# A two-layer gated cross-attention kernel: the query weights multiplied into the keys, and x's second batch sent from SyncE's queue behind the first weights

## The chip, the cores and the metric

The kernel runs on all 8 NeuronCores of one Trainium2 chip, in one launch, with no traffic between the cores. The metric is the device time in microseconds (us) of the slowest core. Five engines work side by side in a core: PE (TensorE, matrix products), DVE (VectorE), ACT (ScalarE), POOL (GpSimd) and SP (SyncE, here only a source of DMAs). Each runs its own list of instructions in order and waits on semaphores for the others.

## The reference, cut to what matters

x is 4 batches of 512 rows of 128 numbers, the context 4 batches of 32 rows. Two layers follow each other, each an attention of x over the context and an expert network, both scaled by a tanh of a gate and added to x.

```python
x = x + tanh(g_xattn[0]) * L0_xattn(layernorm(x), ctx, ctx, mask1, ...)   # 16 heads of 8, softmax over 32 keys
x = x + tanh(g_ffn[0]) * L0_ffn(layernorm(x), ...)        # 8 experts, each takes its best 256 of all 2048 rows
x = x + tanh(g_xattn[1]) * L1_xattn(ctx, layernorm(x), mask2, ...)
x = x + tanh(g_ffn[1]) * L1_ffn(layernorm(x), ...)        # 16 routed experts, top 4 per row, 2 shared
# in an attention
q = n @ Wq.T + bq;  k = ctx @ Wk.T + bk;  v = ctx @ Wv.T + bv      # n is the normalised x
scores = einsum('bhqd,bhkd->bhqk', q, k) / sqrt(8)
```

## The kernel before, in words

**What a core does.** Since layer 0's experts choose rows from all 2048, every core computes layer 0's attention and routing for all four batches (its own first), and everything behind the choice only for its own 256 rows. The products need float32 accuracy: an operand is split into a rounded part (`_hi`) and the rest (`_lo`), and three fast products hi·hi, lo·hi, hi·lo are summed.

**What sets the order.** `ORDER` is a table with one list per engine. An entry `NAME:a:b` is a stage, and each engine issues its share of the stages in the order of its own list. The stages the text speaks of, b being the batch and a the layer or a part:
- `K`: keys from the context (PE, L723). `V`: values. `LN:a:b`: PE turns the normalised x (L717) and ACT copies it to `XT` (L550); a is 0 ahead of layer 0's attention, 1 ahead of its router, 2 and 3 the same for layer 1.
- `Q:a:b`: PE makes the queries from `XT` (L743, bank 1), ACT writes `Q_hi` with the bias (L559), DVE `Q_lo` (L1076).
- `KS` (DVE) and `KP` (POOL): the keys are split and spread over a block diagonal of 16 heads x 32 keys, `K_hi` and `K_lo` (L380 to L387), 512 columns for each batch.
- `SM:j:b`: scores of tile j once more for the row maxima (PE L757, L758; DVE L1086 reads them, L1094, L1095 write `nm`). `NT`: maxima turned (PE L768, DVE L1101). `ST`: scores proper, transposed, four groups of 128 columns (PE L782 to L788), each followed by ACT's exponential to `PT` (L572). `PV`: attend (L806, L810), ACT's inverse sums (L583, L585). `WG`: DVE weighs (L1109). `O`: projection (L822, L825; bank 1), DVE adds to `X` (L1119).
- `LS`: statistics on DVE (L1060, L1063) and `rstd` on ACT (L614, L616) or on POOL (L451, L452), whichever list has it. `LA`: DVE normalises (L398).
- `R0`, `RP`, `TT`, `TU`, `CN`, `RK`, `P1`, `C1`, `P2`, `C2`, `H1`, `H2`, `SE`: routing of layer 0 and the choice of the rows by counting ranks (`CN` is one count, on ACT L657 or on DVE L1298; `RK` on DVE begins at L1307). `UP0`, `DN`, `BD`: layer 0's experts. `M0`, `M1`: masks to rows on DVE (L1216).
- `R1`, `GA`, `TG`: layer 1's router, gates (DVE, last L1193) and their turning. `UP1`: hidden of layer 1 (PE L947 to L949, ACT's Gelu L690), nine chunks of 128 in three parts, each chunk in its own half of a bank. `SG`: gates spread (PE L956), times hidden on DVE (L1203). `DN1`: down products (L973). `FA`: final add (L1208).
- `KW:n:m`: n idle products on PE (L915), which nobody reads.

**Banks.** The eight PSUM banks are used in turn, bank 0 for all that is turned, bank 1 for `K`, `Q`, `O`, `R0`, `R1`, banks 2 and 3 for `SM` and `SG`, 4 and 5 for `ST`, `UP0` and `UP1`. A stage that fills a bank first waits until its last content was read (`may_fill`).

**Loads.** ACT's queue sends x's batches 0 and 1; SyncE's queue sends the first part of the packed weights `W` (`EARLY`), a mask, the values' weights (`QUERY`), more mask parts, x's batches 2 and 3, the large rest (`LATE`), then the experts' weights.

## Time and profile before

| | us |
|---|---|
| median of 3 runs | 141.25 (141.01 to 142.58) |
| the profiled execution | 140.5 |
| its slowest core's span (core 4), from first to last instruction | 138.3 |
| spans of the 8 cores | 134.1 to 138.3 |
| PE busy | 108.9 of 138.3 (79%) |
| DVE busy | 86.9 (63%) |
| ACT busy | 57.2 (41%) |
| POOL busy | 30.3 (22%) |

All times below are those of core 4 in the profiled execution, from the start of its span. About 2.2 us of the execution's own time lie outside the span. Records of PE overlap: a product's record lasts longer than the distance to the next one's start, so busy time is not work at full speed.

### The profile page before, as it was taken

The page shows a single profiled execution, that of the slowest core. Times are in us where ns is not written, and L with a number is a line of the kernel's source. Part 1 is how long each engine was busy: PE and PEld are TensorE (multiplying, and loading weights), DVE is VectorE, ACT ScalarE, POOL GpSimd, SP SyncE. Part 2 cuts the span into 40 slices and gives each one's busy share as a digit, 9 for nine tenths or more (in the row PEclk, how much of TensorE's full clock was granted, in tenths as well). Part 3 has the DMA queues.
Part 4 walks back from the last instruction along what each step waited for, and adds up shares of the span by engine and source line. Part 5 has one row for each costly group of instructions (what it writes and reads, how often), then busy time and mean ns, then how long its engine had stood idle before and what let it go on. Part 6 is the DMA issues. An engine that isn't in the chain of part 4 may idle for free. (4 is left out here: it accounts for less than half of the span.)

```text
span 138.3 us, 1889 instructions; the slowest of 8 cores (134.1 to 138.3 us)
## 1 busy us (share of the span) xinstructions
PE 108.9 (79%) x587; PEld 70.9 (51%) x587; DVE 86.9 (63%) x300; ACT 57.2 (41%) x123; POOL 30.3 (22%) x51
## 2 busy tenths in 40 slices
PE   0209778897698988689999998989696992399992
PEld 0107343453464564355389557968453451267681
DVE  5259999928537969997486753968771604362441
ACT  3320421064164283986898653305432042154400
POOL 4200069897991000047003000000000000200000
PEclk9999999999999999959999999999999599555999
DMA  4899995959000000000000000000000000000001
GB/s 37 238 219 315 333 263 144 273 125 285 14 0 0 0 0 5 2 0 0 2 0 5 0 0 0 0 0 0 0 5 0 0 0 2 0 0 0 0 5 38
DMA packets 7576, 7.98 MB, mean 58 GB/s; under 512 B 486, under 2 KB 6862, under 8 KB 7439
## 3 DMA queue, kind: packets, MB, share of 16 engines
q1 hardware_dynamic: 5839, 6.05, 16.7%
q0 software_dynamic: 672, 1.29, 3.6%
q10 hardware_dynamic: 1056, 0.52, 1.4%
q8 instruction: 5, 0.08, 0.3%
q14 instruction: 4, 0.03, 0.1%
HBM read 7.73 MB, written 0.13 MB: 57 GB/s over the span
## 5 line engine op out<-in xcount | busy, mean ns | idle before, releaser
L451 POOL TENSOR_SCALAR vare<-mv 128x4 f32<-128x4 f32 (+1 forms) x6 | 1.4, 234 | 82.1 <-DVE mv L1063 82.1
L572 ACT ACTIVATE PT<-bank 128x512 f32<-128x512 f32 (+1 forms) x20 | 11.1, 556 | 16.7 <-PE bank L788 11.3
L1086 DVE TENSOR_REDUCE mx<-bank 128x16 f32<-128x512 f32 x18 | 12.1, 684 | 6.8 <-PE bank L758 6.6
L550 ACT ACTIVATE XT<-bank 128x512 f32<-128x512 f32 (+1 forms) x10 | 5.5, 553 | 18.9 <-PE bank L717 16.0
L861 PE MATMUL bank<-wdn,MID 128*128 128x256 f32 (+1 forms) x48 | 11.5, 385 | 0.0
L782 PE MATMUL bank<-Q_hi,K_hi 128*128 128x512 f32 (+1 forms) x20 | 11.2, 558 | 0.4 <-ACT MID L592 0.4
L757 PE MATMUL bank<-K_hi,Q_hi 128*128 128x512 f32 x18 | 9.2, 529 | 2.4 <-ACT Q_hi L559 1.3
L915 PE MATMUL bank<-idle 128*128 128x512 bf16 x34 | 10.9, 461 | 0.0
L1060 DVE BATCH_NORM_STATS2 stats<-X 128x6 f32<-128x128 f32 x36 | 7.9, 279 | 2.9 <-DMA X<-in_x 2.6
L861 PEld LDWEIGHTS bank<-wdn,MID 128*128 128x128 f32 (+1 forms) x48 | 8.7, 190 | 1.8 <-issue 0.8
L398 DVE TENSOR_SCALAR XN<-X,mv,rstd 128x128 f32<-128x128 f32 x24 | 6.7, 339 | 4.3 <-POOL rstd L452 2.1
L717 PE MATMUL bank<-W,XN 128*128 128x128 f32 x24 | 5.0, 321 | 4.8 <-DVE XN L398 3.9
L1109 DVE TENSOR_TENSOR AT<-bank,AT 128x512 f32<-128x512 f32 (+1 forms) x5 | 3.2, 638 | 8.4 <-ACT AT L585 8.4
L784 PE MATMUL bank<-Q_lo,K_hi 128*128 128x512 f32 (+1 forms) x20 | 8.0, 401 | 0.0
L783 PE MATMUL bank<-Q_hi,K_lo 128*128 128x512 f32 (+1 forms) x20 | 8.0, 400 | 0.0
L743 PE MATMUL bank<-XT,W 128*128 128x512 f32 (+1 forms) x10 | 5.0, 582 | 2.9 <-ACT XT L550 2.1
L758 PE MATMUL bank<-W,shift 128*128 128x512 bf16 x18 | 7.3, 404 | 0.0
L717 PEld LDWEIGHTS bank<-W,XN 128*128 128x128 f32 x24 | 3.5, 162 | 6.8 <-issue 5.2
L788 PE MATMUL bank<-shift,W 128*128 128x512 bf16 x16 | 6.5, 406 | 0.0
L538 ACT ACT_TABLE_LOAD x5 | 6.4, 1283 | 0.1
L1203 DVE TENSOR_TENSOR HG<-bank,HG 128x256 f32<-128x256 f32 x8 | 3.1, 421 | 4.9 <-PE bank L956 4.9
L452 POOL TENSOR_TENSOR rstd<-vare,minus_half 128x4 f32<-128x4 f32 (+1 forms) x6 | 5.9, 992 | 0.5
(211 smaller groups left out, 254.7 us busy)
## 6 DMA issues: line engine op xcount, KB each, us to landing
W<-in_weights SPq DMA_DIRECT2D x1, 1171.5 KB, 9.9
wdn<-in_w_down SPq DMA_DIRECT2D x2, 512.0 KB
TAB<-in_w_up SPq DMA_DIRECT2D x1, 682.0 KB, 9.7
...
```

The costliest lines, as they stand in the source:

```text
L398: eng.tensor_scalar(XN[:, n % DEPTH, j, :], X[:, t, :], mv[:, t, 0:1], rstd[:, t:t + 1], ALU.subtract, ALU.mult).then_inc(xn_done[n], 1)
L572: act.activation(PT[:, n % 2, c, 0:s], bank[k][:, 0:s], ACT.Exp).then_inc(read_out[k], 1)
L717: ins = pe.transpose(bank[TP][:, 128 * j:128 * j + 128], XN[:, n % DEPTH, j, :], ident)
L757: pe.matmul(bank[k][:], Q_hi[:, n % DEPTH, t], K_hi[:, at, :], start=True, stop=False)
L758: fill(k)(pe.matmul(bank[k][:], shift[layer][:, b, t], w16("mask_rows"), start=False, stop=True))
L782: pe.matmul(o, K_hi[:, at, r], Q_hi[:, n % DEPTH, 0:s], start=True, stop=False)
L783: pe.matmul(o, K_lo[:, at, r], Q_hi[:, n % DEPTH, 0:s], start=False, stop=False)
L784: pe.matmul(o, K_hi[:, at, r], Q_lo[:, n % DEPTH, 0:s], start=False, stop=False)
L861: ins = pe.matmul(bank[k][:, 2 * D * (g % 2):2 * D * (g % 2) + 2 * D], MID[0:rows_in, NF * g + f, 128 * j:128 * j + 128], wdn[0:rows_in, f ...
L915: pe.matmul(bank[k][:], idle[:, 0:128], idle[:], start=True, stop=True)
L1060: ins = dve.bn_stats(stats[:, t0 + j, :], X[:, t0 + j, :])
L1086: dve.tensor_reduce(mx[:, t0 + j, :], bank[k][:].rearrange("p (h k) -> p h k", h=H), AX_X, ALU.max)\
```

## The change

The scores are `q·k` with `q = Wq n + bq`. The kernel now computes `Wq` times the block of keys once and multiplies the normalised x by that. The bias goes in by adding 1 to each of x's 128 normalised numbers, whose sum is zero, and by adding `(bq - sum of the row of Wq)` to the weights times 128.
- `Q` is gone. `LN:0:b` and `LN:2:0` fill bank 1 instead of bank 0, ACT writes `N_hi` straight from there (L560) and DVE `N_lo` (stage `NL`, L1118). `XT` is written for `LN:1` and `LN:3` alone.
- New stages. `QW` (DVE, three instructions, L1093 to L1095) makes `WQ`. `KP` (DVE, one instruction over 512 columns, L1102) places the keys. `KQ` (PE): four products of 32 rows and 512 columns for layer 0 (L739, banks 0, 7, 4, 5), one of 128 rows for layer 1 (L733, bank 1). For each, ACT writes `K_hi` (L548) and DVE `K_lo` (L1110), 512 columns. `KS` and all of POOL's `KP` are gone.
- x's batch 1 is no longer the second DMA of ACT's queue but the sixth of SyncE's, ahead of the remaining masks.
- `UP1` and `SG` go by pairs of chunks: five Gelus of 512 columns (the last 256) for nine of 256, four DVE products of 512 for eight of 256.
- The table `ORDER` is a new one. One count goes from ACT (9 to 8) to DVE (7 to 8). `LS:1:1` and `LS:3:0` go from POOL to ACT, `LS:1:3` from ACT to POOL. The idle products `KW` stand elsewhere (34 of them before and 34 after).

```diff
+N_OFFSET = 1.0
+KQ_BANKS = [TP, SU, ST0, ST1]
+def ln_bank(a):
+    return TP if a % 2 else PQ
...
             weights_part(MASKING)
-            sp.dma_start(mask0[64:96, S:B * S], mask_t0[:, S:B * S]).then_inc(mask_in[0], 16)
-            for b in range(2, B):
+            for b in range(1, B):
                 t = slice(TB * b, TB * b + TB)
                 sp.dma_start(X[:, t, :], x_dram[:, t, :]).then_inc(x_in[b], 16)
+                if b == 1:
+                    sp.dma_start(mask0[64:96, S:B * S], mask_t0[:, S:B * S]).then_inc(mask_in[0], 16)
...
-            for b in range(2):
-                t = slice(TB * b, TB * b + TB)
-                act.dma_start(X[:, t, :], x_dram[:, t, :]).then_inc(x_in[b], 16)
+            act.dma_start(X[:, 0:TB, :], x_dram[:, 0:TB, :]).then_inc(x_in[0], 16)
...
+                act.activation(keys_of(K_hi, layer, g), key_sums(layer, k), ACT.Copy).then_inc(keys_hi[layer], 1)
...
-                act.activation(Q_hi[:, n % DEPTH, 0:s], bank[PQ][:, 0:s], ACT.Identity,
-                               bias=cols[:, 2 * layer:2 * layer + 1]).then_inc(q_hi_done, 1)
+                act.activation(N_hi[:, n % DEPTH, 0:s], bank[k][:, 0:s], ACT.Copy, bias=N_OFFSET).then_inc(n_hi_done, 1)
...
+            def keys_by_queries(layer):
+
+                is_read(pe, PQ, "K", layer)
+                pe.wait_ge(wq_done[layer], 1)
+                if layer:
+                    may_fill(pe, PQ, "KQ", 1, 0)
+                    fill(PQ)(pe.matmul(bank[PQ][:], WQ[:, 1, :], KP[1][:].rearrange("p h k -> p (h k)"),
+                                       start=True, stop=True))
+                    return
+                for g, k in enumerate(KQ_BANKS):
+                    may_fill(pe, k, "KQ", 0, g)
+                    r = slice(32 * g, 32 * g + 32)
+                    fill(k)(pe.matmul(bank[k][:].rearrange("p (b h k) -> p b h k", b=B, h=HC), WQ[r, 0, :], KP[0][r, :, :].rearrange("p h (b k) -> p b h k", b=B),
+                                      start=True, stop=True, tile_position=(32 * g, 0)))
...
-                is_read(pe, TP, "LN", 2 * layer, b)
-                fill(PQ)(pe.matmul(bank[PQ][:, 0:s], w(f"wq{layer}"), XT[:, b, 0:s], start=True, stop=True))
...
+            def query_weights(layer):
+
+                wq = w(f"wq{layer}")
+                add = wq_add[:, layer:layer + 1]
+                dve.wait_ge(w_in[LATE if layer else EARLY], 16)
+                link(dve.tensor_reduce(wq_sum[:, layer:layer + 1], wq, AX_X, ALU.add))
+                link(dve.tensor_tensor(add, cols[:, 2 * layer:2 * layer + 1], wq_sum[:, layer:layer + 1], ALU.subtract))
+                dve.tensor_scalar(WQ[:, layer, :], wq, float(D), add, ALU.mult, ALU.add).then_inc(wq_done[layer], 1)
...
+            def keys(layer, g):
+
+                k = keys_bank(layer, g)
+                is_full(dve, k, "KQ", layer, g)
+                dve.wait_ge(keys_hi[layer], g + 1)
+                dve.tensor_tensor(keys_of(K_lo, layer, g), key_sums(layer, k), keys_of(K_hi, layer, g).bitcast(F32),
+                                  ALU.subtract).then_inc(read_out[k], 1)
```

What the new table does is seen in the engines' own instructions. First PE, from its start to the first scores for the maxima. `W` there is the packed weights, `KP0` and `WQ` the new operands, `idle` the idle products. Before:

```order
L723 MATMUL bank1<-W 128x128
L734 MATMUL bank6<-W,ctx4 128x128 x4
L915 MATMUL bank3<-idle 128x512 x4
L717 MATMUL bank0<-W,XN 128x128 x4
L743 MATMUL bank1<-XT,W 128x512
```

And now:

```order
L725 MATMUL bank1<-W 128x128
L739 MATMUL bank0<-KP0,WQ 128x512
L739 MATMUL bank7<-KP0,WQ 128x512
L739 MATMUL bank4<-KP0,WQ 128x512
L739 MATMUL bank5<-KP0,WQ 128x512
L751 MATMUL bank6<-W,ctx4 128x128 x4
L718 MATMUL bank1<-W,XN 128x128 x4
```

The four `KQ` products moved in behind `K`, and the turned x is followed by no query product.

Second, DVE from the context's copy on, where `bank2` and `bank3` hold scores for the maxima. Before:

```order
L1060 BN_STATS stats<-X 128x6 x4
L1063 BN_AGGR mv<-stats 128x2 x4
L398 TENSOR_SCALAR XN<-X,mv,rstd 128x128 x4
L1216 TENSOR_SCALAR shift0<-HG 32x512
L380 CAST kcol_hi<-kcol 128x128
L381 TENSOR_TENSOR kcol<-kcol,kcol_hi 128x128
L387 TENSOR_TENSOR K_hi<-W,kcol_hi 128x512
L387 TENSOR_TENSOR K_lo<-W,kcol 128x512
L1223 TENSOR_TENSOR VB0<-bank6,W 128x512
```

And now:

```order
L1102 SCALAR_TENSOR_TENSOR KP0<-bank1,W 128x512
L1093 TENSOR_REDUCE wq_sum<-W 128x1
L1094 TENSOR_TENSOR wq_add<-W,wq_sum 128x1
L1095 TENSOR_SCALAR WQ<-W,wq_add 128x128
L1077 BN_STATS stats<-X 128x6 x4
L1080 BN_AGGR mv<-stats 128x2 x4
L1259 TENSOR_SCALAR shift0<-HG 32x512
L412 TENSOR_SCALAR XN<-X,mv,rstd 128x128 x4
L1077 BN_STATS stats<-X 128x6 x4
L1080 BN_AGGR mv<-stats 128x2 x4
L1259 TENSOR_SCALAR shift0<-HG 32x512
L1110 TENSOR_TENSOR K_lo<-bank0,K_hi 128x4x128
```

The key work stands ahead of the first statistics, batch 0 is normalised before batch 1's statistics, and the statistics of batches 2 and 3 went behind batch 0's maxima.

Third, PE from layer 1's projection to its hidden. Before:

```order
L822 MATMUL bank1<-bias_rows,one_rows 128x256
L825 MATMUL bank1<-W,AT 128x128 x2
L717 MATMUL bank0<-W,XN 128x128 x2
L833 MATMUL bank1<-W,XT 128x16 x2
L915 MATMUL bank5<-idle 128x512 x4
L947 MATMUL bank4<-XT_hi,wup1_hi 128x256
```

And now:

```order
L929 MATMUL bank4<-idle 128x512 x4
L836 MATMUL bank1<-bias_rows,one_rows 128x256
L839 MATMUL bank1<-W,AT 128x128 x2
L929 MATMUL bank3<-idle 128x512 x4
L929 MATMUL bank2<-idle 128x512 x3
L718 MATMUL bank0<-W,XN 128x128 x2
L847 MATMUL bank1<-W,XT 128x16 x2
L961 MATMUL bank4<-XT_hi,wup1_hi 128x256
```

The idle products between the router and the hidden are gone, and eleven stand ahead of the turned x, seven of them behind the projection.

## Rows read from the trace of the kernel before

**Rows 1.** The page's slices, 40 of 3.46 us: PE's granted clock in tenths.
```profile
PEclk9999999999999999959999999999999599555999
```

**Rows 2.** Windows: start:end, length, busy us (and instructions) of PE, PEld, DVE, ACT, POOL, then granted clock, DMA share, GB/s.
```profile
18.12:27.60 9.48, 7.41 (x33) 3.95 (x32) 8.90 (x26) 1.29 (x2) 8.33 (x13) 1.00 0.83 219
27.60:38.00 10.40, 8.26 (x52) 4.73 (x51) 6.05 (x17) 4.56 (x8) 9.24 (x13) 1.00 0.53 142
...
58.00:68.00 10.00, 9.62 (x48) 5.30 (x48) 7.74 (x32) 7.33 (x18) 4.05 (x5) 0.83 0.01 2
...
117.00:123.00 6.00, 3.09 (x11) 1.99 (x11) 2.84 (x13) 1.30 (x3) 0.95 (x2) 0.50 0.00 0
```

**Rows 3.** Timeline to 38 us: start, us, engine, line, operation, count, [idle before <- releaser].
```profile
5.54 0.43 DVE L1381 COPY ctx<-W 128x512 f32<-128x512 f32 x1 [1.57 <-DMA W<-in_weights]
...
7.15 0.88 DVE L1060 BATCH_NORM_STATS2 stats<-X 128x6 f32<-128x128 f32 x4 [1.18 <-DMA X<-in_x]
...
9.86 0.87 DVE L1060 BATCH_NORM_STATS2 stats<-X 128x6 f32<-128x128 f32 x4 [1.42 <-DMA X<-in_x]
...
11.06 1.08 DVE L398 TENSOR_SCALAR XN<-X,mv,rstd 128x128 f32<-128x128 f32 x4
...
19.48 0.69 DVE L1086 TENSOR_REDUCE mx<-bank 128x16 f32<-128x512 f32 x1
...
26.33 0.40 DVE L1101 COPY shift<-bank 32x512 bf16<-32x512 bf16 x1
...
37.31 1.12 PE L743 MATMUL bank<-XT,W 128*128 128x512 f32 x2 [0.78 <-DVE X L1119]
```

**Rows 4.** Groups by line and form: count, busy us, mean ns of one, idle before it.
```profile
L550 ACT ACTIVATE XT<-bank 128x512 f32<-128x512 f32 x8 | 4.8, 595 | 12.7 <-PE bank L717 9.9 <-PE bank L702 2.8
...
L1076 DVE SCALAR_TENSOR_TENSOR Q_lo<-bank,W,Q_hi 128x512 fp32r<-128x512 f32 x4 | 2.9, 737 | 0.7 <-ACT Q_hi L559 0.7
```

**Rows 5.** Timeline, the ranks and the third batch's weighing.
```profile
66.87 0.18 DVE L1307 TENSOR_TENSOR rank<-ranks,W 128x16 f32<-128x16 f32 x1 [0.94 <-ACT unread_a L657]
...
68.93 0.69 DVE L1109 TENSOR_TENSOR AT<-bank,AT 128x512 f32<-128x512 f32 x1 [0.76 <-ACT AT L585]
```

**Rows 6.** Timeline, from the choice to layer 1's queries.
```profile
98.68 0.28 DVE L1216 TENSOR_SCALAR shift<-mask 32x256 bf16<-32x256 int32 x1
...
104.28 0.38 ACT L550 ACTIVATE XT<-bank 128x256 f32<-128x256 f32 x1 [1.12 <-PE bank L717]
...
105.52 0.47 ACT L559 ACTIVATE Q_hi<-bank,W 128x256 fp32r<-128x256 f32 x1 [0.85 <-PE bank L743]
```

**Rows 7.** Timeline, two normalisations of layer 1, `rstd` by ACT, then by POOL.
```profile
102.35 0.25 DVE L1063 BATCH_NORM_AGGREGATE mv<-stats 128x2 f32<-128x6 f32 x2
...
103.26 0.60 DVE L398 TENSOR_SCALAR XN<-X,mv,rstd 128x128 f32<-128x128 f32 x2 [0.66 <-DVE mv L1063]
...
117.39 0.25 DVE L1063 BATCH_NORM_AGGREGATE mv<-stats 128x2 f32<-128x6 f32 x2
...
118.85 0.60 DVE L398 TENSOR_SCALAR XN<-X,mv,rstd 128x128 f32<-128x128 f32 x2 [1.21 <-issue]
```

**Rows 8.** The chain that ended last, pieces of it: start, us, what.
```profile
121.58 1.71 PE bank L915 x4
123.28 0.21 PE bank L947
...
127.72 0.12 PE bank L949
...
130.01 0.64 PE bank L973 x4
...
135.46 0.03 issue
```

**Rows 9.** Timeline of the tail, ACT's table for Gelu and DVE's last gate.
```profile
122.31 1.28 ACT L538 ACT_TABLE_LOAD   x1
...
124.84 0.19 DVE L1193 TENSOR_TENSOR g<-gres,g 128x32 bf16<-128x32 f32 x1
```

More of the change, by code:

```diff
@@ L142, in bank_uses @@
         elif name == "LN":
-            use(TP, name, a, b)
+            use(ln_bank(a), name, a, b)
+        elif name == "KQ" and a == 0:
+            for g in range(NC):
+                use(KQ_BANKS[g], name, a, g)
+        elif name == "KQ":
+            use(PQ, name, a, 0)
         elif name == "K":
@@ L183, in bank_uses @@
         elif name == "UP1":
-            for c in thirds(a):
-                use(ST0 + c % 2, name, c)
+            use(ST0 + a % 2, name, a)
         elif name == "SG":
@@ L191, in bank_uses, with chunks_of @@
     return uses
-def thirds(part):
-    return range(CH1 // 3 * part, CH1 // 3 * part + CH1 // 3)
+def chunks_of(pair):
+    return range(2 * pair, min(2 * pair + 2, CH1))
 def spread(ap, axis, n):
@@ L375, in keys_at, with key_groups, keys_of, keys_bank @@
             return B if layer else b
[L377 to L389 removed]
+        def key_groups(layer):
+            return 1 if layer else NC
+        def keys_of(tile, layer, g):
+            if layer:
+                return tile[:, B, :]
+            return tile[:, 0:B, 128 * g:128 * g + 128]
+        def keys_bank(layer, g):
+            return PQ if layer else KQ_BANKS[g]
+        def key_sums(layer, k):
+            return bank[k][:] if layer else bank[k][:].rearrange("p (b h) -> p b h", b=B)
         def normalise_on(eng, a, b):
@@ L393, in normalise_on @@
             if n >= DEPTH:
[L395 removed]
+                before = list(nth_ln)[n - DEPTH]
+                is_full(eng, ln_bank(before[0]), "LN", *before)
             for j in range(ln_tiles(a)):
@@ L682, in _ @@
                     tables("gelu_and_others")
-                    for c in thirds(a):
-                        k = ST0 + c % 2
-                        is_full(act, k, "UP1", c)
-                        if c == 0:
-                            for q in range(B):
-                                act.wait_ge(mask_done[(0, q)], 1)
-                        act.activation(HG[:, c, :], bank[k][:, 0:OWN], ACT.Gelu).then_inc(read_out[k], 1)
+                    k, chunks = ST0 + a % 2, chunks_of(a)
+                    is_full(act, k, "UP1", a)
+                    if a == 0:
+                        for q in range(B):
+                            act.wait_ge(mask_done[(0, q)], 1)
+                    act.activation(HG[:, chunks.start:chunks.stop, :].rearrange("p c s -> p (c s)"),
+                                   bank[k][:, 0:OWN * len(chunks)], ACT.Gelu).then_inc(read_out[k], 1)
         @block.tensor
@@ L756, in scores_for_max @@
                 t = slice(128 * j, 128 * j + 128)
-                pe.matmul(bank[k][:], Q_hi[:, n % DEPTH, t], K_hi[:, at, :], start=True, stop=False)
+                pe.matmul(bank[k][:], N_hi[:, n % DEPTH, t], K_hi[:, at, :], start=True, stop=False)
                 fill(k)(pe.matmul(bank[k][:], shift[layer][:, b, t], w16("mask_rows"),
@@ L781, in scores @@
                     o = bank[k][:, 0:s]
-                    pe.matmul(o, K_hi[:, at, r], Q_hi[:, n % DEPTH, 0:s], start=True, stop=False)
-                    pe.matmul(o, K_lo[:, at, r], Q_hi[:, n % DEPTH, 0:s], start=False, stop=False)
-                    pe.matmul(o, K_hi[:, at, r], Q_lo[:, n % DEPTH, 0:s], start=False, stop=False)
+                    pe.matmul(o, K_hi[:, at, r], N_hi[:, n % DEPTH, 0:s], start=True, stop=False)
+                    pe.matmul(o, K_lo[:, at, r], N_hi[:, n % DEPTH, 0:s], start=False, stop=False)
+                    pe.matmul(o, K_hi[:, at, r], N_lo[:, n % DEPTH, 0:s], start=False, stop=False)
                     if c == 0:
@@ L941, in up1 @@
                     pe.wait_ge(wup1_hi_in, 16)
-                for c in thirds(part):
-                    k = ST0 + c % 2
-                    may_fill(pe, k, "UP1", c)
-                    o = bank[k][:, 0:OWN]
+                k = ST0 + part % 2
+                may_fill(pe, k, "UP1", part)
+                for i, c in enumerate(chunks_of(part)):
+                    o = bank[k][:, OWN * i:OWN * i + OWN]
                     rows_of = slice(128 * c, 128 * c + 128)
```

211 lines of the change are left out of this document (104 added, 107 removed).

## The prediction

> **What bounds the kernel now.** I read the windows first, then the timeline. No engine bounds the whole. From 18.12 to 27.6 us DVE does: it is busy 8.90 of 9.48 us, PE 7.41 [rows 2]. From 58 to 68 us PE is busy 9.62 of 10, DVE 7.74 and ACT 7.33 [rows 2], so three lists lock into each other there. Behind the choice of the rows the work is one chain with little beside it, and there each removed hand-over counts in full. PE's clock is granted at half (1.2 GHz) in one slice near 60 us and in several late ones, a product of 256 columns then taking 0.21 us of the chain for 0.12 at 2.4 GHz [rows 1, 8].
>
> **The front.** DVE copies the context until 5.97, then waits 1.18 us for x's batch 0 at 7.15, and 1.42 us for batch 1 at 9.86. It normalises batch 0 only at 11.06, behind batch 1's statistics, and reads the first scores at 19.48. The first shift stands at 26.33 [rows 3]. New are ahead of batch 0's statistics: one operation over 512 columns from PSUM (0.74, as L1076 [rows 4]) and three small ones (0.9 us together with their hand-overs, an estimate from the 0.43 us of 512 columns and the 0.69 us of a reduction [rows 3]). They start when PE has written the keys, about 6.5, and end at 8.1. The cover for them is the wait for x, so about 1 of their 1.6 us costs something. Then my walk down DVE's new list: statistics 1.2 (9.86 to 11.06 holds them with their aggregation [rows 3]) to 9.3, ACT's `rstd` 0.66 [rows 7], normalising 1.08 to 11.0.
>
> Batch 1 of x now follows five parts on SyncE's queue. All of them and both batches together are the same amount as before, only batch 1 comes last of it and not in the middle, so I put it at 11 us in place of 9.86 (an estimate; 9.86 and 12 are its bounds). DVE isn't ready for it earlier: hidden. What it costs without that cover: up to 1.1 us. The Trainium skill says on the page "DMA: Bandwidth & Descriptors", section "Issuing engines are not separate DMA queues", that queues of different engines run on the same 16 DMA engines and interleave. By that rule the move changes only the sequence of arrivals, x's batch 0 coming no earlier than 7.15; if it came 1 us earlier the sum would be the same, as DVE is with the keys until 8.1.
>
> On: statistics of batch 1 to 12.3, a mask to 12.7, two `K_lo` (0.69 each, as other reads of 512 columns from PSUM [rows 3]) to 14.1, normalising to 15.2, values 1.4 to 16.6, `N_lo` 0.74 [rows 4] to 17.3. PE is ready by then: the four `KQ` products start at 8.2 and take between 0.9 us (side by side) and 3.7 us (one after another, 8 records at half the clock), ACT's fourth `K_hi` (0.6) ends near 13.6, N_hi near 14.3, five idle products 2.1 at half clock. So the first scores are read at 17.3 for 19.48, and behind them six operations of 0.7, `nm` 0.6 and a mask 0.4 lead to the first shift at 22.7 for 26.33: **-3.6 us** there.
>
> **What the middle leaves of it.** DVE pays back. Statistics of batches 2 and 3 (2 x 1.2) stand behind this point now, they stood ahead of it. `QW` for layer 1 is 0.9, `KP` 0.74, `K_lo` 0.69, one more count 0.5: 2.9 us new. If none of the 5.4 hides, the middle ends at -3.6 + 5.4 = **+1.8 us**. If all hides in DVE's idle time, -3.6 stays. A second payback is bank 1: `O:0:0`, `K:1:0`, `LN:0:2` fill it in a row, and `ST:0:1` stands behind them on PE. Where PE waited 0.78 us at 37.31 [rows 3] it now waits for DVE's add 0.69, PE's keys 0.35, DVE's `KP` 0.74 and three hand-overs of 0.1: 2.1 us, 1.3 more. Against these, each query product (two records, 1.12 us long, the next product about 0.5 behind) and each `XT` copy of 0.60 is gone from three batches [rows 3, 4]. Queries of batch 3 gain nothing, for ACT makes them behind three counts, which wait for the rivals on DVE. My walk through the three lists reaches the ranks at 66.0 for 66.87 and the third weighing at 68.1 for 68.93 [rows 5]. I take **-0.8 us**, between +1.8 and -3.6, as it is this far that the stages of all lists were followed. The rest to the choice has the same stages in nearly the same order: 0. `LS:1:3` on POOL costs 0.55 more than on ACT [rows 7], but the statistics stand ahead of a count of 0.7 now.
>
> **Behind the choice.** The mask of layer 1, 0.28 us at 98.68, stood between gate and combination and is now in a wait: **-0.3 us** [rows 6]. From the turned x (104.28) to `Q_hi` (105.52) copy and query product go, 1.24 us, and nothing takes their place: **-1.24 us** [rows 6]. The five idle products for three behind the scores would at half clock end 0.7 us late; I count nothing and keep 0.7 for the range. `rstd` of the last normalisation goes to ACT: from DVE's aggregation end to `XN` it is 1.21 us by POOL (117.64 to 118.85) and 0.66 by ACT (102.60 to 103.26), **-0.55 us** [rows 7]. Its cover is that seven idle products end before the turned x: 1.5 us at full, 3.0 at half clock in a wait of 3; at half the 0.55 is lost.
>
> **The tail.** Four idle products, 1.71 us, lie on the chain between router and hidden, and are gone [rows 8]. So `UP1` starts at 121.6 for 123.28 (before's times throughout). ACT's table is in at 123.59, the gates are at 125.03 in any case [rows 9]. At half clock: pairs of 1.28 us end at 122.9, 124.2 and, the first bank being read at 124.25, 125.5; turned gates 126.2; fourth pair 127.2, spread gates 0.85, fifth 0.64 to 128.7 for the 130.01 of the first down product; from there to the end it was 5.45 us (130.01 to 135.46), of which two spreads, 0.3, now lie ahead: 133.8 for 135.46, **-1.7 us**. At full clock the gates hold it: Gelus 0.6 each from 123.6, DVE's first product of 512 columns at 127.1, end 132.2, **-3.3 us**. The stretch 117 to 123 was wholly at half [rows 2] and PE stays thinly used there, so I take **-2.3**, nearer the first.
>
> **Sum.** -0.8 - 0.3 - 1.24 - 0.55 - 2.3 = -5.2 us on a span of 138.3 and an execution of 140.5. The median of the runs is 0.75 above that execution, and I apply the difference to it: 141.25 - 5.2 = **136.0 us**.
>
> **Rivals.**
> - *The tail runs at full clock.* For: idle products stand in PE's longest late wait. Against: the wait of 1 us before and 1 us behind the turned x stays. Tail -3.3: 135.0 us. The Trainium skill, page "TensorE: Matmul & The Clock Gate", part "The HAM clock gate", says that idleness throttles and activity releases the clock, which speaks for this rival; the half-rate stretch behind thin use in [rows 2] agrees.
> - *The front's gain is kept.* Middle -3.6: 133.2 us. For: DVE is busy only 6.05 of 10.4 us from 27.6 on [rows 2]. Against: bank 1's chain and the counts.
> - *DVE is the bound to the ranks.* Middle +1.8: 138.6 us. For: 94% busy at the front, and 5.4 us are put behind it. Against: it idled in waits for PE.
> - *Slower.* DVE holds PE up so often between 28 and 66 us that the clock falls there. The one such stretch shows the price: granted 0.83 over 10 us is 3.4 us at half, 1.7 us of work [rows 2]. It decides over DVE's +1.8 from the third stretch on: 138.6 + 5.1 = 143.7 us. Against: rows show one stretch [rows 1].
> - *Hardly a change.* DVE's bound with one or two such stretches: 140.3 to 142.0 us.
>
> **How the numbers follow.** Forecast 0.45, full clock 0.20, gain kept 0.09, DVE bound 0.14, hardly a change 0.08, slower 0.04. A measurement of this kernel can tell about 1%, 1.4 us, from no change: faster by more 0.87, within 0.09, slower 0.04. The range leaves out the two last and part of the DVE bound above, and below what a kept gain at full clock would add: 132.8 to 139.7 us.
>
> **What would show it.** First maxima read near 17.3 and first shift near 22.7; PE's wait ahead of `LN:0:2` about 2.1 us; ranks near 66, third weighing near 68; scores of layer 1 straight behind the turned x; 0.66 us from last aggregation to `XN`; `UP1` straight behind the router; clock in the 20 last us. It is wrong if x's batch 1 comes after 12 us, if the ranks come at 66.87 or later, or if the seven idle products run into the turned x.

## The result, and the profile after

The changed kernel takes 137.26 us (median of 4 runs, 136.00 to 139.04) where the kernel before takes 141.13 beside it; the ratio is 0.9665, its 95% interval 0.9595 to 0.9734. Six further runs of the same kernel gave 137.54 against 141.14. So it is faster by 3.6 to 3.9 us; the forecast was 5.2, and the time lies in the range. In some runs single cores show a lower granted clock and the time is a few per cent longer, as in both profiled executions of the changed kernel (139.04 and, in the repeat, 138.73 us); the ratios with intervals are of the other runs alone, and for the kernel before, the changed kernel and the three fastest variants the mean spans below move by 0.2 us at most if those runs are left out.

The profiled execution took 139.04 us. Its cores, first the slowest, one of the fastest, and core 4, which was read before:

```profile
core 0: 137.2 us, clock 0.913
core 1: 130.8 us, clock 0.973
core 4: 132.0 us, clock 0.960
```

The slices of core 0, from the page; they answer to [rows 1]:

```profile
PEclk9999977999757999999999999999968999965589
```

Half clock stands now at two places where it did not stand before, near 20 us and near 36 us. The windows of core 4, the same as [rows 2]:

```profile
18.12:27.60 9.48, 8.50 (x46) 4.06 (x45) 8.67 (x32) 2.39 (x4) 5.75 (x11) 1.00 0.91 220
27.60:38.00 10.40, 4.15 (x26) 3.18 (x23) 8.53 (x20) 1.53 (x3) 4.17 (x4) 0.75 0.39 144
58.00:68.00 10.00, 9.57 (x51) 4.93 (x51) 8.68 (x36) 8.28 (x21) 0.00 (x0) 1.00 0.01 3
117.00:123.00 6.00, 5.89 (x32) 5.21 (x33) 3.56 (x20) 3.38 (x6) 0.00 (x0) 0.72 0.00 0
```

From 27.6 to 38 us the roles have turned: PE fell from 8.26 to 4.15 us of work, DVE rose from 6.05 to 8.53 (2.5 us of it are the stall shown next), and the granted clock fell to 0.75. The late window is at 0.72 for 0.50. The timeline of core 4 to 44 us, which answers to [rows 3]:

```profile
4.25 0.43 DVE L1424 COPY ctx<-W 128x512 f32<-128x512 f32 x1 [0.28 <-DMA W<-in_weights]
5.10 0.75 DVE L1102 SCALAR_TENSOR_TENSOR KP<-bank,W 128x512 f32<-128x512 f32 x1 [0.42 <-PE bank L725]
...
6.48 0.86 DVE L1077 BATCH_NORM_STATS2 stats<-X 128x6 f32<-128x128 f32 x4
...
8.49 1.11 DVE L412 TENSOR_SCALAR XN<-X,mv,rstd 128x128 f32<-128x128 f32 x4 [0.29 <-ACT rstd L616]
...
15.44 1.28 DVE L1128 TENSOR_REDUCE mx<-bank 128x16 f32<-128x512 f32 x2
...
20.97 0.41 DVE L1143 COPY shift<-bank 32x512 bf16<-32x512 bf16 x1
...
29.95 3.06 POOL L508 TENSOR_TENSOR wup_lo<-TAB,wup_hi 128x1364 fp32r<-128x1364 f32 x1 [1.32 <-DMA wup_hi<-in_w_up]
30.26 3.60 DVE L412 TENSOR_SCALAR XN<-X,mv,rstd 128x128 f32<-128x128 f32 x4
...
34.35 0.69 DVE L1161 TENSOR_TENSOR X<-bank,X 128x512 f32<-128x512 f32 x1
35.18 0.60 PE L725 MATMUL bank<-W 128*128 128x32 f32 x2 [3.80 <-DVE X L1161]
36.63 1.12 PE L718 MATMUL bank<-W,XN 128*128 128x128 f32 x4 [0.84 <-DVE KP L1102]
```

The first maxima are read at 15.44 us for 19.48, and the first shift stands at 20.97 for 26.33. Then four normalisations that took 1.11 us at 8.49 take 3.60 at 30.26, beside a 3.06 us subtraction of POOL, and PE waits 3.80 us behind them. The later places, which answer to [rows 5 to 9]:

```profile
65.69 0.18 DVE L1350 TENSOR_TENSOR rank<-ranks,W 128x16 f32<-128x16 f32 x1 [0.68 <-ACT unread_a L655]
...
67.70 0.69 DVE L1151 TENSOR_TENSOR AT<-bank,AT 128x512 f32<-128x512 f32 x1
...
97.81 1.40 ACT L603 ACTIVATE GO<-bank,G 128x128 f32<-128x128 f32 x5 [1.81 <-DVE G L1410]
...
100.56 0.29 DVE L1172 TENSOR_TENSOR X<-bank,X 128x128 f32<-128x128 f32 x1 [0.26 <-PE bank L939]
...
103.41 0.38 ACT L560 ACTIVATE N_hi<-bank 128x256 fp32r<-128x256 f32 x1 [1.12 <-PE bank L718]
...
115.44 0.60 DVE L412 TENSOR_SCALAR XN<-X,mv,rstd 128x128 f32<-128x128 f32 x2 [0.66 <-DVE mv L1080]
...
117.69 0.39 PE L961 MATMUL bank<-XT_hi,wup_hi 128*128 128x256 f32 x1
...
120.85 0.19 DVE L1235 TENSOR_TENSOR g<-gres,g 128x32 bf16<-128x32 f32 x1
...
129.16 0.61 DVE L1251 SCALAR_TENSOR_TENSOR X<-bank,g_tanh,X 128x128 f32<-128x128 f32 x2 [1.77 <-PE bank L990]
```

On core 4 every step from the ranks on is earlier, the last add by 6.3 us (135.48 before). But core 4 was before's slowest core and is now a fast one, so one core flatters the change. From the timelines of all eight cores I therefore took the same places and averaged them, for before over its 8 cores, for the changed kernel over the 16 of its two profiles, and for the two variants that turned out to matter most (their runs follow):

| mean over the cores, us | before | changed | forecast of the step | split later | fastest variant |
|---|---|---|---|---|---|
| first maxima read | 18.87 | 16.25 | | 16.20 | 16.75 |
| first shift | 25.74 | 21.54 (-4.20) | -3.6 | 21.49 | 22.05 |
| from there to DVE's first X add | 10.24 | 12.46 (+2.22) | | 10.88 | 10.88 |
| ranks | 65.82 | 65.75 (-0.07) | -0.8 | 63.67 | 63.44 |
| third weighing to layer 1's `Q_hi` or `N_hi` | 36.99 | 35.76 (-1.23) | -1.54 | 35.80 | 36.33 |
| last `PT` of layer 1 to last `XN` | 6.33 | 5.78 (-0.55) | -0.55 | 5.78 | 5.78 |
| last `XN` to first hidden | 3.87 | 2.25 (-1.62) | } -2.3 | 2.25 | 2.66 |
| first hidden to last X add | 12.34 | 12.80 (+0.46) | } | 11.67 | 10.54 |

The rows are not quite the whole: the ranks to the third weighing give 0.05 us, and layer 1's `N_hi` to its last `PT` another 0.29 (6.56 to 6.27), for which the forecast counted nothing. All together the last add comes 3.4 us earlier in these profiled executions.

The gain up to the first shift falls into three parts in the same means. The first normalising starts at 9.15 us for 10.14 (-1.0), for batch 0 no longer waits for the statistics of batch 1. From there to the first maxima it is 7.10 us for 8.73 (-1.6); the query product and the copy to `XT` ahead of it are gone from this way. From the first maxima to the first shift it is 5.29 for 6.86 (-1.6), DVE having no statistics to make in between. The multiplied weights and the new order were not run apart, so these are places where time went, and not what either would bring alone.

The mean span of a core over all runs is a second, sharper measure than the time, which is that of the slowest of eight: 137.0 us for before (33 runs, 264 spans), 132.8 for the changed kernel (10 runs, 80 spans; 132.6 in the six runs of the repeat, with a standard error of 0.3).

### The profile page after: what moved, and what is told of

It is laid out like the page before. It is cut to its first block and busy times, and to the rows that moved or that the text cites. A ratio compares the mean times of both kernels' runs of the same rounds, so it can differ in the third digit from the quotient of the medians.

```text
span 137.2 us, 1877 instructions; the slowest of 8 cores (130.8 to 137.2 us)
## 1 busy us (share of the span) xinstructions
PE 110.0 (80%) x580; PEld 72.2 (53%) x587; DVE 90.8 (66%) x307; ACT 55.1 (40%) x117; POOL 20.0 (15%) x38
## 3 DMA queue, kind: packets, MB, share of 16 engines
q1 hardware_dynamic: 6367, 6.32, 16.5%
q0 software_dynamic: 672, 1.29, 4.2%
## 5 line engine op out<-in xcount | busy, mean ns | idle before, releaser
L766 PE MATMUL bank<-K_hi,N_hi 128*128 128x512 f32 x18 | 9.7, 551 | 2.8 <-ACT N_hi L560 2.6
L796 PE MATMUL bank<-N_hi,K_hi 128*128 128x512 f32 (+1 forms) x20 | 11.3, 567 | 0.2 <-ACT PT L572 0.2
L875 PE MATMUL bank<-wdn,MID 128*128 128x256 f32 (+1 forms) x48 | 11.5, 385 | 0.0
L929 PE MATMUL bank<-idle 128*128 128x512 bf16 x32 | 8.6, 398 | 1.0 <-ACT MID L592 0.7
L412 DVE TENSOR_SCALAR XN<-X,mv,rstd 128x128 f32<-128x128 f32 x24 | 8.0, 394 | 1.7 <-DVE mv L1080 1.3
L798 PE MATMUL bank<-N_lo,K_hi 128*128 128x512 f32 (+1 forms) x20 | 8.2, 408 | 0.0
L797 PE MATMUL bank<-N_hi,K_lo 128*128 128x512 f32 (+1 forms) x20 | 8.1, 407 | 0.0
L560 ACT ACTIVATE N_hi<-bank 128x512 fp32r<-128x512 f32 (+1 forms) x5 | 2.7, 547 | 12.2 <-PE bank L718 12.2
L766 PEld LDWEIGHTS bank<-K_hi,N_hi 128*128 128x128 f32 x18 | 3.6, 201 | 6.1 <-ACT N_hi L560 3.5
L1110 DVE TENSOR_TENSOR K_lo<-bank,K_hi 128x512 fp32r<-128x512 f32 x5 | 3.3, 685 | 4.9 <-ACT K_hi L548 4.9
L592 ACT ACTIVATE MID<-bank,bup 128x256 f32<-128x256 f32 (+1 forms) x12 | 5.4, 469 | 1.5 <-PE bank L863 1.4
## 6 DMA issues: line engine op xcount, KB each, us to landing
W<-in_weights SPq DMA_DIRECT2D x1, 1171.5 KB, 11.2
wup_hi<-in_w_up POOLq DMA_DIRECT2D x1, 682.0 KB, 10.6
```

Source lines behind the costliest of these rows:

```text
L412: eng.tensor_scalar(XN[:, n % DEPTH, j, :], X[:, t, :], mv[:, t, 0:1], rstd[:, t:t + 1], ALU.subtract, ALU.mult).then_inc(xn_done[n], 1)
L766: pe.matmul(bank[k][:], N_hi[:, n % DEPTH, t], K_hi[:, at, :], start=True, stop=False)
L796: pe.matmul(o, K_hi[:, at, r], N_hi[:, n % DEPTH, 0:s], start=True, stop=False)
L797: pe.matmul(o, K_lo[:, at, r], N_hi[:, n % DEPTH, 0:s], start=False, stop=False)
L798: pe.matmul(o, K_hi[:, at, r], N_lo[:, n % DEPTH, 0:s], start=False, stop=False)
L875: ins = pe.matmul(bank[k][:, 2 * D * (g % 2):2 * D * (g % 2) + 2 * D], MID[0:rows_in, NF * g + f, 128 * j:128 * j + 128], wdn[0:rows_in, f ...
```

## The experiments

**The changed kernel again,** with no edit, to measure the variants against.

> The changed kernel once more, unchanged, as the measure for the variants of it. In its first profile three cores of eight ran the hidden of layer 1 at half clock and took 14.2 us from its first product to the last add, the five others 11.0 to 11.6. Theory A (a core falls into either pattern by the phase of its clock): again some cores of each, the mean span of all cores 133.2 us within 0.5, the time near 136.8. Rival B: that profile was an exception, all cores take 11 to 11.6 us there, and the mean span is 132.5 or less.

137.54 us (135.16 to 139.03), mean span 132.6, a little under the 132.7 to 133.7 of theory A. In the tail it is theory A: five cores of eight took 14.2 us from the first hidden product to the last add, three 11.0 to 11.7. With the first profile it is 8 of 16 cores. The collision of DVE with POOL was not there on every core either: on three cores of eight the four L412 took 1.09 us, on five 2.36 to 3.83, as on seven of eight in the first profile (on the eighth the mask behind them took 3.17 us for 0.42). From the first shift to DVE's first X add it is 10.87 us on the three cores without it and 12.14 to 13.62 on the thirteen others of the two profiles. One of the three, core 3, where the data of the subtraction landed late:

```profile
31.70 1.09 DVE L412 TENSOR_SCALAR XN<-X,mv,rstd 128x128 f32<-128x128 f32 x4
...
32.85 3.33 POOL L508 TENSOR_TENSOR wup_lo<-TAB,wup_hi 128x1364 fp32r<-128x1364 f32 x1 [2.78 <-DMA wup_hi<-in_w_up]
```

**POOL's long subtraction moved behind two `rstd`.**

```diff
     "gpsimd": """
-        OP:4:0 OP:5:0 LS:0:2 OP:1:0 OP:3:0 LS:1:0 LS:0:3 LS:1:2 OP:2:0 LS:1:3""",
+        OP:4:0 OP:5:0 LS:0:2 OP:1:0 LS:1:0 LS:0:3 OP:3:0 LS:1:2 OP:2:0 LS:1:3""",
```

> The changed kernel with one stage of POOL moved: its subtraction over 1364 columns (wup_lo, L508) stands behind the rstd of LS:0:3 and no longer ahead of LS:1:0. Theory A (POOL's long subtraction holds DVE's normalising beside it): the four L412 operations of LA:0:2 take about 1.1 us together and not 3.60, DVE's first X add comes near 32 for 34.35 us, the first product of ST:0:1 near 35 for 37.4, the slices at half clock near 35 us go, and the whole is 0.5 to 1.5 us faster than 136.3. Rival B (the loads that still run then, or the data, make them slow): the four stay near 3.6 us and the time does not move. Rival C (the four go fast, but the middle gives it all back before the ranks): ranks stay at 65.7 us, time 136.3.

135.12 us (133.17 to 135.93) against 141.69; ratio 0.9553 (0.9484 to 0.9622). Mean span 130.6. Timeline of its core 4:

```profile
30.96 1.09 DVE L412 TENSOR_SCALAR XN<-X,mv,rstd 128x128 f32<-128x128 f32 x4
...
32.53 0.69 DVE L1161 TENSOR_TENSOR X<-bank,X 128x512 f32<-128x512 f32 x1
33.37 0.53 PE L725 MATMUL bank<-W 128*128 128x32 f32 x2 [1.29 <-DVE X L1161]
34.74 1.12 PE L718 MATMUL bank<-W,XN 128*128 128x128 f32 x4 [0.84 <-DVE KP L1102]
```

The normalisations take 1.09 or 1.10 us on all eight cores, the X add comes 1.8 us sooner, PE's wait is 1.29 for 3.80. The mean of the ranks moves from 65.75 to 63.67, the mean span from 132.8 to 130.6: the 2 us go through to the end. From the first shift to the X add it is 10.88 us, what the three cores without the collision took in the repeat. Theory A, with two parts wrong: it expected 0.5 to 1.5 us of gain and there are 2, and six of the eight cores still fall to half clock between 33 and 40 us; the waits of 1.29 and 0.84 us remain there.

**x's batch 1 back on ACT's queue,** the rest as changed.

```diff
-            act.dma_start(X[:, 0:TB, :], x_dram[:, 0:TB, :]).then_inc(x_in[0], 16)
+            for b in range(2):
+                t = slice(TB * b, TB * b + TB)
+                act.dma_start(X[:, t, :], x_dram[:, t, :]).then_inc(x_in[b], 16)
```

(and on SyncE's queue the mask first, then batches 2 and 3)

> The changed kernel with x's batch 1 back as the second DMA of ACT's queue and the mask ahead of batch 2, as before. Theory A: it is batch 1 on SyncE's queue that let the first weights land 1.3 us sooner. The context copy comes back to about 5.5 for 4.25 us, the first maxima are read near 16.7 for 15.44, and the middle hides most: 0 to 0.5 us slower than 136.3. Rival B: the whole 1.3 us goes through to the end, 137.6 us. Rival C: the weights land at 4.25 us without the move too, and nothing changes.

138.91 us (136.47 to 140.50), mean span 133.4 for 132.8. The copy of the context, which waits for the first weights, starts at 5.12 us in the mean of the cores, as before (5.13), and at 4.70 in the changed kernel (4.79 and 4.61 in its two profiles); core 4 of this run:

```profile
5.11 0.43 DVE L1425 COPY ctx<-W 128x512 f32<-128x512 f32 x1 [1.14 <-DMA W<-in_weights]
```

So the move brings the weights about 0.4 us forward, the first maxima 0.56 (16.81 for 16.25), and about 0.6 us reach the end, which is no more than two standard errors of that difference. Theory A in kind, with a smaller step: the 1.29 us seen on core 4 was mostly that core, whose copy starts anywhere from 4.13 to 5.54 us in the traces of all the kernels here.

**Layer 1's `K_lo` behind batch 3's normalising.**

```diff
-... LA:1:0 KQ:1:0 LA:0:3 SM:0:2 ...
+... LA:1:0 LA:0:3 KQ:1:0 SM:0:2 ...
```

> The changed kernel with DVE's K_lo of layer 1 (KQ:1:0, L1110) behind the normalising of batch 3 (LA:0:3), where DVE idled 3.55 us for K_hi. Theory A: the four L412 operations of batch 3 move from 44.58 into that idle time at about 40.4 us, DVE's list behind it is 1.1 us ahead, but PE's scores set the ranks: they stay within 0.3 us of 65.7 and the time within 0.4 us of 136.3. Rival B: DVE is what holds the middle, and ranks and end come about 1 us earlier, 135.3 us.

137.71 us, mean span 132.6 for 132.8, ranks 65.60 for 65.75: theory A. DVE's idle 3.55 us ahead of `K_lo` was off the path.

**Four idle products put back between router and hidden,** taken from the seven behind the projection.

```diff
-        O:1:0 KW:4:93 KW:3:82 LN:3:0 R1:0:0 UP1:0:0 ...
+        O:1:0 KW:3:82 LN:3:0 R1:0:0 KW:4:95 UP1:0:0 ...
```

> The changed kernel with four idle products back between layer 1's router and its hidden, and the four taken away from the seven behind the projection. Theory A: they lie on the chain. The hidden starts 0.85 us (full clock) to 1.71 us (half clock) later against the router, and the end comes 1 to 2 us later than 136.3. Rival B: the table of Gelu and the gates hold the tail anyway, so the end moves less than 0.4 us. Rival C: the clock rises earlier for them and the end comes earlier.

137.67 us, mean span 133.0 for 132.8. The hidden does start up to 1.6 us later against the last `XN`, but no core has 14.2 us behind it, all 11.2 to 11.7. From the last `XN` to the end it is 14.98 us in the mean for 15.05. Theory A had the cost, rival C the gain, and they cancel: what the prediction counted as removed cost was the price of the clock. The other traces bear this out. In the six profiles with the changed kernel's tail, its own two and those of four variants, 14 of 48 cores take 14.2 us; in the four with the idle products behind the router none of 32 does.

**The tail's part of the change alone, in the kernel before.**

```diff
-        ... O:1:0 LN:3:0 R1:0:0 KW:4:55 UP1:0:0 ...
+        ... O:1:0 KW:4:93 KW:3:82 LN:3:0 R1:0:0 UP1:0:0 ...
```

(and `LS:3:0` from POOL's list to ACT's)

> The kernel before with the tail's part of the change alone: the four idle products between router and hidden taken away, eleven put ahead of the last turned x, and the last rstd on ACT instead of POOL. The prediction's terms for these are 0.55 and up to 1.7 us. Theory A: rstd to XN 0.66 for 1.21 us, hidden 1.7 us closer behind the router, mean span of the cores 1 to 2 us below the 137.0 of before. Rival B: with single chunks and without the products the clock stays at half in the tail on most cores and gives 1.7 us or more back: mean span 136.5 to 138. Rival C: the gates hold the hidden, and only 0.5 us comes of it.

144.23 us against 141.14; ratio 1.0181 (1.013 to 1.0232): slower, by 1.3 to 2.3%; mean span 139.8 for 137.0. `rstd` gives its 0.55 us and the hidden stands 2.25 us behind the last `XN` for 3.87, but its first product to the last add takes 15.4 to 18.4 us for 12.0 to 12.8. Rival B, and worse than its numbers (136.5 to 138).

**The same with the four idle products kept.**

```diff
-        ... O:1:0 LN:3:0 R1:0:0 KW:4:55 UP1:0:0 ...
+        ... O:1:0 KW:4:93 KW:3:82 LN:3:0 R1:0:0 KW:4:55 UP1:0:0 ...
```

> The kernel before with the tail's part of the change (eleven idle products ahead of the last turned x, the last rstd on ACT), but with the four idle products between router and hidden kept. Theory A (it was their removal that put the whole hidden of single chunks at half clock, 15.4 to 18.4 us from its first product to the last add for 12.0 to 12.9 of before): 12 us or less there, 14.6 to 16 from the last XN, mean span 136 for 137.0 of before and 139.8 without them. Rival B (the eleven ahead do the harm): 15 us or more again, mean span 139 or more.

142.97 us against 141.58; ratio 1.0102 (1.0021 to 1.0183), mean span 137.6 for 137.0, where theory A had 136 and rival B 139 or more. Five cores take 12.2 to 12.5 us, as theory A has it, three take 18.3, as rival B. Windows of one of these three (core 1):

```profile
118.00:121.00 3.00, 1.90 (x12) 1.35 (x10) 2.29 (x16) 2.35 (x5) 0.00 (x0) 1.00 0.00 0
121.00:124.00 3.00, 2.58 (x13) 1.75 (x13) 0.43 (x2) 1.31 (x4) 0.00 (x0) 0.77 0.00 0
124.00:127.00 3.00, 3.00 (x12) 2.35 (x12) 0.84 (x3) 1.18 (x4) 0.00 (x0) 0.50 0.00 0
...
130.00:133.00 3.00, 3.00 (x13) 2.37 (x13) 0.81 (x3) 0.00 (x0) 0.00 (x0) 0.50 0.00 0
133.00:136.00 3.00, 3.00 (x16) 3.00 (x16) 0.38 (x2) 0.00 (x0) 0.00 (x0) 0.50 0.00 0
136.00:139.00 3.00, 0.79 (x6) 0.59 (x4) 0.61 (x2) 0.00 (x0) 0.00 (x0) 0.96 0.15 44
```

And of core 4 of the kernel before:

```profile
115.00:118.00 3.00, 0.72 (x5) 0.56 (x5) 1.64 (x6) 0.00 (x0) 0.23 (x1) 0.84 0.01 3
118.00:121.00 3.00, 1.09 (x5) 0.83 (x5) 1.11 (x4) 0.38 (x1) 0.72 (x1) 0.50 0.00 0
...
127.00:130.00 3.00, 2.88 (x18) 1.94 (x17) 0.76 (x2) 1.78 (x6) 0.00 (x0) 0.95 0.00 0
130.00:133.00 3.00, 3.00 (x22) 2.26 (x21) 1.61 (x4) 0.22 (x1) 0.00 (x0) 1.00 0.02 5
```

Before, the clock falls at 117 us, while PE waits anyway (0.72 and 1.09 us of work in 3), and is back for the down products. With idle products in that wait it holds full speed beyond 121 us, PE being busy 1.90 of 3 behind them, and falls only then, at 122.6 us: nearly every down product runs at half, and the clock is back at 136.3, when they are nearly done, though PE was busy 3.00 of 3 for four windows. So both of my readings were too simple. I read these windows so: idle products don't just add clock, they also move the moment of its fall, and into the busy stretch is the worst place. The other cores agree: before, the late fall comes from 1.9 us ahead of the last `XN` to 0.7 behind it and lasts 6.8 or 10.2 us; with the eleven products alone (the run above) it comes 2.1 to 3.6 us behind it and lasts 10.2 to 17.1. The changed kernel with the same eleven takes 15.05 us from the last `XN` to the last add where that run takes 18.68. The pairs of chunks are the likely reason, but they were not run alone, so this is not shown.

**Layer 1's keys behind the scores of batch 1,** on top of the moved subtraction: PE's wait for DVE's `KP` and one product leave the chain ahead of `LN:0:2`.

```diff
-        ... O:0:0 K:1:0 LN:0:2 ST:0:1 KQ:1:0 SM:0:2 LN:1:0 ...
+        ... O:0:0 LN:0:2 ST:0:1 K:1:0 SM:0:2 LN:1:0 KQ:1:0 ...
-        ... O:0:0 KP:1:0 LS:1:0 NL:0:2 LA:1:0 KQ:1:0 LA:0:3 SM:0:2 SM:1:2 ...
+        ... O:0:0 LS:1:0 NL:0:2 LA:1:0 LA:0:3 KP:1:0 SM:0:2 KQ:1:0 SM:1:2 ...
```

(the first pair in PE's list, the second in DVE's; ACT's `KQ:1:0` goes behind `LN:1:0`)

> The kernel with POOL's long subtraction moved (run before this), and with layer 1's keys (K, KP, KQ) behind the scores of batch 1 instead of ahead of the turned x of batch 2. PE then waits for DVE's X add alone ahead of LN:0:2. Theory A (bank 1's chain holds the scores of batch 1): their first product comes 1.3 to 1.6 us earlier, near 34.0 for 35.5, DVE's idle 4.7 us ahead of the scores for the maxima shrinks, the ranks come near 62.8 for 64.1 (median of the cores) and the mean span of the cores falls by 1 to 1.5 us from 130.6. Rival B: the scores of batch 1 come earlier, but DVE's later work makes the ranks stay at 64.1 and the span at 130.6.

140.56 us, mean span 134.3: 3.7 us slower than without it. Timeline of its core 5:

```profile
38.15 3.07 POOL L508 TENSOR_TENSOR wup_lo<-TAB,wup_hi 128x1364 fp32r<-128x1364 f32 x1
...
38.27 3.81 DVE L412 TENSOR_SCALAR XN<-X,mv,rstd 128x128 f32<-128x128 f32 x4 [0.21 <-issue]
41.99 0.74 DVE L1102 SCALAR_TENSOR_TENSOR KP<-bank,W 128x512 f32<-128x512 f32 x1
42.88 1.28 PE L733 MATMUL bank<-KP,WQ 128*128 128x512 f32 x2 [3.28 <-DVE KP L1102]
```

I had moved batch 3's normalising under the subtraction. It is the same collision at another place, and behind it PE waits 3.28 us and the cores run 3.4 to 10.2 us at half clock between 41 and 54 us. The ranks, which theory A had near 62.8 us, come at 67.72 in the mean for 63.67. The half clock of 34 to 40 us is gone on all eight cores, as theory A wanted of the front.

**The same with four idle products more in the tail** (`R1:0:0 KW:4:95 UP1:0:0`, and all seven behind the projection kept).

> The run before with four idle products more, between layer 1's router and its hidden, and none taken away. Theory A (the lost clock in the tail costs a core about 2.7 us when it happens, the products 0.9 to 1.7 us always): no core takes 14.2 us from the first product of the hidden to the last add, all 11.0 to 11.6, the mean span rises by 0.2 to 0.9 us and the slowest core's stays or falls by up to 1. Rival B: they cost their 1.7 us on every core and the time rises by that. Rival C: a core with half clock there stays so, 14.2 us, and the products come on top.

137.89 us (137.47 to 138.46), mean span 134.3. From the last `XN` to the last add it is 13.2 or 14.1 us on every core, 13.75 in the mean for 14.02, and never 16.5: theory A in the tail. The mean span, which it had 0.2 to 0.9 us longer, is the same, and the time is 2.7 us shorter.

**Split later and four idle products more:** both edits that helped.

> The kernel with POOL's long subtraction moved (mean span of its cores 130.6 us), and four idle products more between layer 1's router and its hidden, as in the run with layer 1's keys moved. Theory A: the front is that of the one (ranks near 64.1 us), the tail that of the other (13.2 or 14.1 us from the last XN to the last add on every core, never 16.5): mean span 130.3, slowest core at most 132.5, time 133.5 to 134.5 and narrower than the 133.2 to 135.9 without them. Rival B: the products cost what they take, time 136.

133.82 us (132.63 to 134.84) against 141.58; ratio 0.946 (0.9385 to 0.9534). Mean span 130.5, as without the products (130.6), but the time, that of the slowest core, is 1.3 us shorter: theory A.

**The same with layer 1's keys moved once more, clear of the subtraction** (DVE's order is `LA:1:0 KP:1:0 SM:0:2 KQ:1:0 LA:0:3 SM:1:2`).

> The run beside it with layer 1's keys behind the scores of batch 1 once more, but now with batch 3's normalising (LA:0:3) behind K_lo, where POOL's long subtraction has ended. Theory A (what made the first try of this slow was that POOL's subtraction held LA:0:3, with DVE's KP and PE behind it): LA:0:3 takes 1.1 us, PE's wait ahead of the layer 1 product is under 1 us for 3.3, the half clock from 40 to 58 us goes, and the ranks come at 62.5 to 63.5. Rival B (the clock falls in 40 to 58 us because the layer's keys stand among the small router steps): ranks near 66 to 67.7 us, mean span 133 or more. Rival C: nothing gained, nothing lost, ranks 64.1.

132.73 us (132.68 to 133.60) against 141.58; ratio 0.9413 (0.9356 to 0.947), the fastest of all. Timeline of its core 4:

```profile
38.82 3.07 POOL L508 TENSOR_TENSOR wup_lo<-TAB,wup_hi 128x1364 fp32r<-128x1364 f32 x1
...
39.32 0.75 DVE L1102 SCALAR_TENSOR_TENSOR KP<-bank,W 128x512 f32<-128x512 f32 x1 [0.60 <-PE bank L725]
...
42.66 1.11 DVE L412 TENSOR_SCALAR XN<-X,mv,rstd 128x128 f32<-128x128 f32 x4
```

The subtraction runs now beside operations that read PSUM, and holds none of them (0.75 us for `KP`, as at 5.10). Mean span 129.7 for 130.5, ranks 63.44 for 64.06. In mechanism it is theory A for the front: PE's wait ahead of the layer 1 product is 0.16 us in its weight load, and the tail is 13.2 us on all eight cores. In size the move is worth 0.6 to 0.8 us, less than the 1 to 1.5 expected of its first try, and the clock still falls on four of the cores between 42 and 48 us. That all eight tails run at full clock was not the aim of this edit: seven of the cores have a fall of 3.4 us near 96 to 102 us instead, where the run before it had one such core, and the stretch from the third weighing to `N_hi` takes 36.33 us for 35.81. Why the fall moved there is open.

**Mask and last `rstd` put back.**

```diff
-        ... C2:0:0 M1:0:0 SE:0:0 BD:0:0 ...
+        ... C2:0:0 SE:0:0 M1:0:0 BD:0:0 ...
```

(and `LS:3:0` from ACT's list to POOL's)

> The changed kernel with two steps put back: layer 1's mask behind SE on DVE, where it stood before, and the last rstd on POOL. The prediction priced them at 0.3 and 0.55 us. Theory A: from ACT's first gated product to DVE's X add it is 2.75 us in either order, so the mask brings nothing; from the last aggregation to XN 1.21 us for 0.66, so the rstd brings its 0.55. Rival B: with the mask back the X add comes 0.3 us later against the gated products. Rival C: the 0.55 us of rstd are lost in the idle products that stand ahead of the turned x.

136.89 us in 2 runs; what is read is the timeline, of its core 0 and then of its core 4:

```profile
98.16 2.17 ACT L603 ACTIVATE GO<-bank,G 128x128 f32<-128x128 f32 x8 [1.81 <-DVE G L1410]
98.16 0.28 DVE L1259 TENSOR_SCALAR shift<-mask 32x256 bf16<-32x256 int32 x1
...
100.91 0.29 DVE L1172 TENSOR_TENSOR X<-bank,X 128x128 f32<-128x128 f32 x1
```

```profile
113.91 0.60 DVE L412 TENSOR_SCALAR XN<-X,mv,rstd 128x128 f32<-128x128 f32 x2 [1.21 <-issue]
```

With the mask back it is 2.75 us from the first gated product to the X add, and 2.75 in the changed kernel (97.81 to 100.56), and on core 4 of the kernel before it was 2.75 too (98.68 to 101.43): the mask cost nothing where it stood. `rstd` on POOL makes the wait 1.21 us again for 0.66. From the last `PT` to the last `XN` it is 6.33 us in the mean of the cores, as before, for 5.78. Theory A twice.

## Why the prediction was right, and where it missed

The direction and the range held; the time came 1.3 us above the forecast (137.26), and 1.5 in the repeat. That the miss is so small is in part luck: the front gave more than was forecast, the middle and the tail less, and the slowest core paid for a stall that no term had. Step by step:

- **The front.** Right in mechanism, undersized: first shift -4.20 us in the mean for -3.6. I had put DVE's keys at 6.5 us; they start at 5.55 in the mean, and at 5.98 with batch 1 back on ACT's queue. The step that failed is "the move changes only the sequence of arrivals": moving batch 1 of x off ACT's queue brought the weights of the other queue about 0.4 us forward, and about 0.6 us at the end. The Trainium skill says on "DMA: Bandwidth & Descriptors", section "Issuing engines are not separate DMA queues", that DMAs of all queues run on the same 16 engines and interleave. The two runs agree with it (the first weights are used at 4.70 us with one early load of x beside them, at 5.12 with two); my inference from it, that only the order would change, was what failed.
- **A sum in it.** The six operations, `nm` and the mask lead from 17.3 to 22.5 us and not to 22.7. Measured, first maxima and first shift are 5.29 us apart.
- **The middle, -0.8 us.** It seems confirmed on core 4 (ranks 65.69 for 66.87), but the mean over the cores is -0.07, and without the collision -2.15 (65.82 to 63.67). So the term was wrong in both directions: I priced what DVE pays back at 2.8 us (-3.6 to -0.8) where it is 2.1 (-4.25 to -2.15), and missed a new stall of 2 us altogether. The 5.4 us of its upper bound add up to 5.2 from their own terms (2.4, 0.9, 0.74, 0.69, 0.5), so that the bound is +1.6 and not +1.8. The stall came, in part at least, of something that I had listed without a price: all of POOL's `KP` is gone. In the kernel before, core 4's POOL came to its long subtraction late, behind two of these placings (timeline):

```profile
36.59 1.05 POOL L387 TENSOR_TENSOR K_lo<-W,kcol 128x512 fp32r<-128x512 f32 x1
37.60 3.16 POOL L498 TENSOR_TENSOR wup_lo<-TAB,wup_hi 128x1364 fp32r<-128x1364 f32 x1
```

  Now it starts at 29.95 us, as soon as its data is in, beside DVE's normalising. Two things let it: the placings are gone, and the new table has it ahead of the `rstd` of batch 3, behind which it stood before. The two were not run apart; putting it back behind that `rstd` is what ended the stall.
- **Bank 1's chain, 2.1 us.** Its terms were right: in the run with the subtraction later it is 2.21 us from the start of DVE's add (32.53) to the product (34.74), with waits of 1.29 and 0.84 us on PE. In the changed kernel the waits are 3.80 and 0.84, the excess being the collision.
- **The rest to the choice, 0.** From the third weighing to the first gated product it is 30.1 us on all 16 cores, and 29.7 on seven of before's eight, so 0.36 us is lost there. One more `rstd` on POOL stands in that stretch; it was not tested alone, and the cause is open.
- **The mask, -0.3 us.** Wrong, it is 0: the gated sum's way over ACT and PE ends later than DVE with the mask does.
- **Copy and query product of layer 1, -1.24 us.** Right: on core 4 the X add gains 0.87 us (101.43 to 100.56) and `N_hi` 2.11 [rows 6].
- **`rstd` on ACT, -0.55 us.** Right, and the seven idle products don't reach the turned x: on core 4 the last ends at 114.97 us, and `XN` begins at 115.44.
- **The tail, -2.3 us.** Wrong in size: -1.16 in the mean (-1.62 and +0.46). The removal gives 1.62 for 1.7. At full clock the forecast of 10.6 us from the first hidden product to the last add is what the fastest variant shows on eight cores of eight (10.5). At half I had 12.2 us, and it is 14.2: I let the clock come back for the down products, as in [rows 8], and on these cores it stays at half far into them (on core 0 to 131.6 us, the products running from 128.05 to 134.63). Half of the cores are so in the two profiles (8 of 16), which adds the 0.46, and the time is that of the slowest of eight.
- **The rivals.** "DVE holds PE up so often that the clock falls" was given 4% with a price, and its mechanism came in part: half clock between 28 and 46 us is 0 before and 5.5 us in the mean of the changed kernel's cores, at one place where PE has little to do; over the whole span it is 11.5 us before, 13.3 now and 6.4 in the fastest variant. "The front's gain is kept" is what moving one stage of POOL brings nearer.

The stall of 2 us follows a rule that I could have read. The Trainium skill says on "SBUF — State Buffer", section "Who interferes with whom", that DVE and POOL share one pair of SBUF ports, and that whichever of a `tensor_scalar` in a two-port mode and a POOL operation comes first blocks the other until it is done, while a DVE operation with one SBUF input outside these modes is not touched. The runs agree: with POOL's subtraction from 29.95 to 33.01, one L412 on core 4 took 2.84 us, from 30.26 to 33.10, and the three others 0.34, so it ended as POOL did; on the eight cores the longest L412 goes from 0.35 to 3.07 us, by where it met the subtraction. Operations that read PSUM beside it kept their 0.75, and batch statistics, which read `X` from SBUF, their 0.28 (in the kernel before and on cores 0, 3 and 4 of the repeat). In which mode L412 ran no trace here shows.
